# A recommendation tower: another order for the first batch's table loads, splits, index loads and marks

**Profiler page.** How to read it: one execution, slowest core, us unless ns; L and a number is a source line. 1 busy time by engine, 2 the same in 40 slices (tenths; PEclk the granted TensorE clock), 3 DMA queues, 4 the chain that set the end, 5 groups by cost and what they waited for, 6 DMA issues and landing times.

```text
span 438.0 us, 7961 instructions
## 1 busy us (share of the span) xinstructions
PE 353.8 (81%) x2800; PEld 331.2 (76%) x2800; DVE 272.7 (62%) x446; ACT 179.3 (41%) x280; POOL 295.0 (67%) x314
## 2 busy tenths in 40 slices
PE   0234549977799699996999789979899799978997
PEld 0134539967799699896889679979889688978976
DVE  3179259989836874858645983688385774594110
ACT  0211114821546227541736154623654173615833
POOL 5787713777777777777777777777777777777000
PEclk9998858998999889998999999999999899989999
DMA  3448422264313742255224632374226531462040
GB/s 121 106 142 229 166 44 42 67 147 100 66 50 76 151 97 59 66 130 120 62 54 98 151 73 54 69 160 93 55 60 139 112 65 50 105 148 55 7 112 5
DMA packets 56559, 40.58 MB, mean 93 GB/s; under 512 B 46222, under 2 KB 50302, under 8 KB 56542
## 3 DMA queue, kind: packets, MB, share of 16 engines
q0 software_dynamic: 9728, 19.94, 20.7%
q1 hardware_dynamic: 34654, 16.82, 14.2%
q10 hardware_dynamic: 12160, 3.59, 3.9%
HBM read 33.16 MB, written 7.17 MB: 92 GB/s over the span
## 4 chain that ended last, share of the span: by engine, by line
POOL 32%; PE 22%; DMA 16%; issue 15%; DVE 7%; SPq 4%; ACT 2%; POOLq 1%; DVEq 0%; ACTq 0%
POOL x L305 32%; DVE marks L371 6%; DMA x<-tbl,index_now 6%; PE ps_g L490 6%; DMA small_sb<-small 4%; PE ps_h L542 4%; PE ps_g L508 4%; PE ps_t L477 3%; DMA wide<-hot_scratch 2%; PE ps_h L577 2%; DMA hot_scratch<-hot_index 2%; SPq L253 1%; ACT prod_store L638 1%; PE ps_h L585 1%; DMA scratch<-prod_store 1%
## 5 line engine op out<-in xcount | busy, mean ns | idle before, releaser
L305 POOL DMA_INDIRECT x<-tbl,index_now x304 | 294.0, 967 | 109.7 <-issue 103.4
L371 DVE TENSOR_SCALAR marks<-wide,row_number 125x513 fp32r<-125x513 f16 (+1 forms) x272 | 159.2, 655 | 20.6 <-DMA wide<-hot_scratch 20.6
L414 DVE COPY x_t<-ps_t 128x512 f32<-128x512 f32 (+1 forms) x80 | 90.1, 1131 | 98.0 <-PE ps_t L477 97.9
L508 PE MATMUL ps_g<-marks,hot_hi 125*128 125x256 f32 x464 | 130.0, 314 | 17.4 <-DVE marks L371 11.4
L508 PE MATMUL ps_g<-marks,hot_lo 125*128 125x256 f32 x464 | 124.9, 303 | 0.0
L508 PEld LDWEIGHTS ps_g<-marks,hot_hi 125*128 125x128 f32 x464 | 99.3, 214 | 18.9 <-issue 17.9
L638 ACT COPY prod_store<-ps_g 108x432 f32<-108x432 f32 x128 | 102.6, 930 | 21.7 <-PE ps_g L490 21.5
L490 PE MATMUL ps_g<-x_t 128*108 128x108 f32 x1024 | 103.1, 259 | 2.2 <-ACT x_t L684 1.3
L490 PEld LDWEIGHTS ps_g<-x_t 128*108 128x108 f32 x1024 | 99.9, 175 | 4.0 <-ACT x_t L684 2.2
L477 PE MATMUL ps_t<-ident,x 128*128 128x128 f32 x304 | 51.7, 295 | 61.3 <-DMA x<-tbl,index_now 49.3
L508 PEld LDWEIGHTS ps_g<-marks,hot_lo 125*128 125x128 f32 x464 | 99.0, 213 | 0.0
(11 more groups left out here) (67 smaller groups left out, 149.5 us busy)
## 6 DMA issues: line engine op xcount, KB each, us to landing
scratch<-prod_store SPq DMA_DIRECT2D x32, 175.5 KB
x<-tbl,index_now POOLq DMA_INDIRECT x304, 2.6
wide<-hot_scratch ACTq DMA_DIRECT2D x24, 125.2 KB
prod_store<-tbl SPq DMA_DIRECT2D x6, 500.0 KB
mlp_store<-scratch SPq DMA_DIRECT2D x24, 117.0 KB
scratch<-prod_store SPq DMA_DIRECT2D x32, 42.2 KB
dense_new<-dense SPq DMA_DIRECT2D x8, 128.0 KB
mlp_store<-w_pair SPq DMA_DIRECT2D x1, 702.0 KB
```

The lines of the kernel that those rows point to most:

```text
L305: pool.indirect_dma_start(out=x[t][:, n, :], out_offset=None, in_=tables[n], in_offset=bass.IndirectOffsetOnAxis(ap=index_now[t][:, n:n + ...
L371: nc.vector.tensor_scalar(marks[u][:, c, :], wide[u % BUFFERS][:, :, 0:THIRD[u]], row_number[:, at:at + 1], None, ALU.is_equal).then_inc(m ...
L414: nc.vector.tensor_copy(x_t[t][:, :].rearrange("p (b n) -> p n b", n=N)[:, 1 + fs.start:1 + fs.stop, :], bank[:, 0:len(fs), :]).then_inc(x ...
L508: last = nc.tensor.matmul(bank[:, k * BATCH:(k + 1) * BATCH], part[:, at:at + D], marks[u][:, c, k * BATCH:(k + 1) * BATCH], start=(c == 0 ...
```

**Starting point.**

| | before |
|---|---|
| time, median of 3 runs (lowest to highest) | 439.23 us (439.07 to 439.67) |
| the profiled execution: its time, its span | 439.84 us, 438.0 us |
| GpSimd (POOL) busy, of it the gathers | 295.0 us (67%), 294.0 us in 304 gathers |
| TensorE (PE) busy | 353.8 us (81%) |
| VectorE (DVE) busy | 272.7 us (62%) |
| ScalarE (ACT) busy | 179.3 us (41%) |
| granted TensorE clock, mean | 0.949 |
| chain that ended last: GpSimd, TensorE, DMA, issue, VectorE | 32%, 22%, 16%, 15%, 7% |

**Reference program.**

```python
e = jnp.stack([tbl_0[ids[:, 0]], ..., tbl_25[ids[:, 25]]], axis=1)       # 2048 x 26 x 128
combined = jnp.concatenate([dense_features[:, None, :], e], axis=1)       # 27 vectors
interactions = jnp.einsum('bnd,bmd->bnm', combined, combined)
z = jnp.concatenate([dense_features, interactions[:, triu_i, triu_j]], axis=1)
h = jnp.concatenate([z, dense_features], axis=1)                          # 607 wide
h = jnp.maximum(h @ W_top1 + b_top1, 0.0)                                 # 512
h = jnp.maximum(h @ W_top2 + b_top2, 0.0)                                 # 256
y = h @ W_top3                                                            # 1
```

**Modification.** SyncE issues the table loads of units 0, 1, 3, 2 and the weight loads in one go, where it used to stop behind unit 0 until the indices had been written to the scratch and both `wide` buffers were filled. ScalarE issues the index write. ScalarE loads the indices of unit 2 after it has rounded the tables of unit 1, and those of unit 3 after the table of unit 3, so both come ahead of its wait on the weights, which stands behind the first batch. VectorE makes half of unit 0's marks before its first chunk copy and the other half after it. The marks of unit 3 and the split of unit 2 come in the second tile; the dense copy comes one chunk later.

```diff
--- before.py
+++ after.py
@@ -48,7 +48,7 @@
     COLS = [sum(HC[:h]) * D for h in range(HOT + 1)]
     UC = [HC[unit[0]] for unit in UNITS]
 
-    SPLIT_ORDER = [0, 3, 1, 2]
+    SPLIT_ORDER = [0, 1, 3, 2]
 
     SPLIT_BY = [sum(len(UNITS[v]) for v in SPLIT_ORDER[:SPLIT_ORDER.index(u) + 1]) for u in range(LOOKUPS)]
 
@@ -59,6 +59,7 @@
                      [[2], [3], [], [], []]]
     INDICES_AFTER = [[[], [2], [3], [], [0]],
                      [[], [1], [], [], []]]
+    INDICES_FIRST = {1: 2, 2: 3}
     LAYER1_AFTER, LAYER23_AFTER = 3, 4
 
     SPLIT_PAIRS_AFTER = (1, 2)
@@ -67,6 +68,8 @@
 
     MARKS_AFTER = [[[(1, 4, 8)], [], [], [(2, 0, 8)], [(3, 0, 10)]],
                    [[], [(0, 0, 4)], [(0, 4, 8)], [], [(1, 0, 4)]]]
+    FIRST_MARKS_AFTER = [[[(0, 4, 8)], [(1, 0, 8)], [], [], [(2, 0, 8)]], [[], [(3, 0, 10)], [], [], []]]
+    FIRST_SPLIT_AFTER = [[[0], [], [1], [3], []], [[2], [], [], [], []]]
     BUFFERS = 2
     THIRDS = 3
     THIRD = [-(-len(unit) * BATCH // THIRDS) for unit in UNITS]
@@ -252,15 +255,6 @@
                 for h in UNITS[u]:
                     sp.dma_start(hot_raw[h], hot_tables[h].rearrange("(p c) d -> p (c d)", c=HC[h])
                                  ).then_inc(hot_in[h], 16)
-                if u == SPLIT_ORDER[0]:
-
-                    sp.wait_ge(hot_index_ready, 1)
-                    sp.dma_start(hot_scratch[:, 0:BATCHES * HOT * BATCH].rearrange("o (r b) -> (o r) b", b=BATCH),
-                                 hot_index[:, :]).then_inc(hot_index_out, 16)
-                    sp.dma_start(hot_scratch[:, BATCHES * HOT * BATCH:], hot_index[0:1, 0:TAIL]
-                                 ).then_inc(hot_index_out, 16)
-                    for b in range(BUFFERS):
-                        sp.wait_ge(wide_in[b], 16)
             sp.dma_start(w_dense2, w_dense.rearrange("(a p) h -> p a h", a=2)).then_inc(weights_in, 16)
             sp.dma_start(w_pair_raw, w_pair.rearrange("p (k h) -> p k h", k=KP)).then_inc(weights_in, 16)
             sp.dma_start(w2_sb[:, :, :], w2.rearrange("p (c h) -> p c h", c=C1)).then_inc(weights_in, 16)
@@ -419,21 +413,18 @@
                 for t in range(SLOTS):
                     for q in range(CHUNKS):
                         take_chunk(i, t, q, first)
-                        if first and t == 0 and q == 0:
-                            split_tables(3)
-                        if first and t == 0 and q == 1:
-                            make_marks(0, 1, 0, UC[1], free=False)
-                        if first and t == 0 and q == 2:
-                            split_tables(1)
-                        if first and t == 0 and q == 3:
-                            split_tables(2)
+                        if first:
+                            for u, c0, c1 in FIRST_MARKS_AFTER[t][q]:
+                                make_marks(0, u, c0, c1, free=u >= BUFFERS)
+                            for u in FIRST_SPLIT_AFTER[t][q]:
+                                split_tables(u)
                         for u, c0, c1 in MARKS_AFTER[t][q]:
                             if t == 1 and u < BUFFERS:
                                 if not last:
                                     make_marks(i + 1, u, c0, c1)
-                            elif not (first and u == 1):
+                            elif not first:
                                 make_marks(i, u, c0, c1)
-                        if t == 0 and q == TAKE_DENSE_AFTER:
+                        if t == 0 and q == TAKE_DENSE_AFTER + first:
                             take_dense(i, first)
                         if not first and (t, q) == SPLIT_PAIRS_AFTER:
                             split_pairs(i - 1)
@@ -444,8 +435,7 @@
                     if not last:
                         hand_index(i + 1, t)
 
-            make_marks(0, 0, 0, UC[0], free=False)
-            split_tables(0)
+            make_marks(0, 0, 0, 4, free=False)
             take_batch(0, first=True)
             dve.wait_ge(weights_in, 64)
 
@@ -700,7 +690,8 @@
                             take_lookup(i, u)
                         for u in INDICES_AFTER[t][q]:
                             if u >= BUFFERS:
-                                load_indices(i, u)
+                                if not first:
+                                    load_indices(i, u)
                             elif not last:
                                 load_indices(i + 1, u)
                     if (t, q) == SPLIT_PAIRS_AFTER and not (isinstance(i, int) and i == 0):
@@ -714,17 +705,23 @@
                                 take_hidden(i - 1, k)
                             take_y(i - 1, isinstance(i, int) and i == 1)
 
+            act.wait_ge(hot_index_ready, 1)
+            act.dma_start(hot_scratch[:, 0:BATCHES * HOT * BATCH].rearrange("o (r b) -> (o r) b", b=BATCH),
+                          hot_index[:, :]).then_inc(hot_index_out, 16)
+            act.dma_start(hot_scratch[:, BATCHES * HOT * BATCH:], hot_index[0:1, 0:TAIL]).then_inc(hot_index_out, 16)
             act.wait_ge(hot_index_out, 32)
-            load_indices(0, 0)
-            load_indices(0, 1)
-
-            for h in [h for u in SPLIT_ORDER for h in UNITS[u]]:
-                act.wait_ge(hot_in[h], 16)
-                nc.scalar.copy(hot_hi[:, COLS[h]:COLS[h + 1]], hot_raw[h]).then_inc(hot_hi_ready, 1)
-            act.wait_ge(weights_in, 64)
+            for u in range(BUFFERS):
+                load_indices(0, u)
+            for k, v in enumerate(SPLIT_ORDER):
+                for h in UNITS[v]:
+                    act.wait_ge(hot_in[h], 16)
+                    nc.scalar.copy(hot_hi[:, COLS[h]:COLS[h + 1]], hot_raw[h]).then_inc(hot_hi_ready, 1)
+                if k in INDICES_FIRST:
+                    load_indices(0, INDICES_FIRST[k])
             slot(0, 0, products=False, mlp=False)
             act.wait_ge(hot_lo_ready, HOT)
             slot(0, 1, mlp=False)
+            act.wait_ge(weights_in, 64)
             slot(1, 0)
             slot(1, 1)
             with act.Fori(2, BATCHES - 1) as i:
```

**Predicted.** GpSimd's 304 gathers, one every 1.25 us, were taken to pace the kernel, with one large hole at the 39th. A net gain of 14.1 - 0.7 - 3 = about 10.5 us gave 428.7 us, range 424.8 to 434.5.

**Effect.** The edit cost 1.3% of the run time.

The changed kernel takes 445.08 us (median of 4 runs, 444.46 to 445.69) beside 439.45 us before (439.07 to 440.73): a ratio of 1.0128, 95% interval 1.0111 to 1.0145. The forecast was 428.7 us.

What follows compares the result with a forecast made beforehand.

Steps and rivals of the forecast that it cites:

- began some 14 us late: GpSimd's hole at the start of the second batch: the 39th gather begins at 71.42 instead of about 57.3, 14.1 us late.
- ScalarE's wait on the weights held the index load of unit 2: On ScalarE: unit 2's index load issued only at 56.06, once the weights had landed; VectorE's third hand-over, done at 70.1, stood behind.
- I put the first marks at 25: On VectorE: first marks start at 25, before 19.94, as the index write and read now run among the table loads.
- its other side: Slower case: bulk loads starve small index transfers, first marks at 40, fourth hand-over at 99, about 443 us; slower given 0.05.
- The 0.07 that it left in all for a kernel that is not faster: Chances given for the whole kernel's time: same 0.02 and slower 0.05, beside faster 0.93.
- About 33 us from the first marks to the third hand-over: VectorE's marks, splits, copies and a TensorE lookup, partly overlapping: estimated 33 us, putting the third hand-over at about 58.
- about 26 from there to the fourth: VectorE's next stretch, 14 us before, becomes about 26 with unit 2's split and unit 3's marks moved in: fourth hand-over at 84.
- The prediction counted 3 us for it: New GpSimd wait in the second batch: fourth hand-over at 84 while GpSimd wants it at 81.5, so 3 us come back.

**Why the prediction was wrong.**

**The main cause of the outcome: the index loads of the first batch were starved by the table and weight loads.** With all bulk loads (the tables and the weights, 4.46 MB behind the first two tables) issued in one go, the two small index loads of ScalarE, issued at 13 us, landed at 36.4 and 50.5 us; before, issued at 14.5, they had landed at 19.9 and 21.5. With SyncE's stop behind the first tables put back, and nothing else changed, the first marks started at 16.9 us and the kernel took 429.8 us instead of 445.1. That one part of the change costs 15.3 us. The rest of it gains 10.6 us against the kernel before (440.43 in that comparison, less 429.79). The difference is a loss of 4.7; the first comparison had measured 5.6, with the kernel before at 439.45.

**That the first gather of the second batch (the 39th) began some 14 us late, for VectorE's third hand-over of indices, and that nothing later would absorb what is won there: right.** With the stop put back this gather began at 58.9 instead of 71.4. The 58th, which waits for the fourth hand-over, began 10.2 us earlier than before (86.0 against 96.2), the last 10.1 us earlier, and the time fell by 10.6 us.

**That ScalarE's wait on the weights held the index load of unit 2 and so the third hand-over: right.** That wait alone, moved in the kernel before, gave 3.4 us. In the changed kernel the weights no longer stand in the chain that ended last.

**"I put the first marks at 25": this step failed.** It is the term of the sum that was mis-sized. They started at 36.5, 16.5 us later than before, not 5. The 5 us was a guess: the first index loads of the kernel before had run beside the gathers alone, and the prediction names no row with one beside the bulk loads. A rough size could have been had from the same trace. From 21.6 to 56 us the kernel before moves 4.46 MB of tables and weights on SyncE's queue, so they take some 34 us:

```profile
q1 hardware_dynamic: 1340, 4.46, 39.9%
```

Small loads that have to share with them may last about as long, and here the second lasted 37 us. The prediction had this case as its other side, with the marks at 40, the fourth hand-over at 99 and 443 us. The runs showed 36.5, 99.7 and 445.1. The 0.07 that it left in all for a kernel that is not faster was far too low for a term with no row under it.

With the stop put back the time, 429.8, came near the forecast of 428.7, but partly by luck: the marks started at 16.9 and not at 25, and from there to the third hand-over it took 40.6 us and not 33, since unit 2's index load now ran among the bulk loads and VectorE waited 9.3 us for it. The two errors nearly cancel.

**About 33 us from the first marks to the third hand-over, and about 26 from there to the fourth: sizes right.** In the changed kernel they are 35.2 (4.5 of it waiting for unit 1's index load) and 28.0; with only the weights held back, where VectorE waited for no index load on the way, the first is 30.0. The longer second stretch is the split of unit 2 and the marks of unit 3, which moved behind the hand-over. All that the change does besides letting the loads go costs about 4 us in the changed kernel, by the timeline mostly this order: with the loads in one go but the old order of work, the third hand-over was at the same place (71.6), the fourth 13.3 us behind it, and the kernel took 441.0 us, not 445.1. The prediction counted 3 us for it. It also let the 39th gather begin as soon as the hand-over came; in the traces it begins 1.3 us after the end of the hand-over, before the change as after it. Part of the second stretch is TensorE's clock. Before the lookup of unit 2 TensorE had been idle for 9.1 us; from 75 to 81 us the clock granted to it was 0.50, the 1.2 GHz level, and a pair of matmuls took 0.43 us, where at the end of the same lookup, from 81 us on at a granted clock of 1.00 (2.4 GHz), it took 0.24. By these spacings about 2.6 us of the lookup's 6.6 are due to the lower clock; that is an estimate.

**The way to +5.6 us, by GpSimd's gathers.** The third hand-over is 1.7 us later, and so is the 39th gather. It takes 2.76 us instead of 0.94, 1.8 more; it starts 0.4 us into a split by VectorE (see the last section). The 58th waits 2.0 us beyond the usual 0.30 for the fourth hand-over, and about 1.1 us of slow gathers that stood ahead of it now stand behind it: it begins 4.55 us late. (The profile names a transpose as what ended that wait, but the hand-over at 99.7 came just ahead of the gather.) With these the 77th is 5.5 us late (125.37 against 119.89) and the last 6.1 (410.60 against 404.52); where the last 0.6 arises was not followed.

**Why the same starvation cost 0.6 us in the kernel before and 15 to 16 in the changed one.** In the kernel before, the third hand-over waited for the weights anyway. With the loads in one go and nothing else changed, the first marks started 15.7 us later and the hand-over came only 1.6 us later: unit 1's index load, landed at 49.7, had merely taken the weights' place. The new order took the weights out of the way, and the index loads were next in line. One change opened the path on which the other did its harm.

How the small load is held up: in the 37.6 us until the second load had landed, 1061 packets of ScalarE's queue passed beside 1356 of SyncE's that are about ten times as large, where the quiet stretch of the kernel before passed 760 in 7.2 us. From 13 to 36.4 us there were 397 beside 961, from 36.4 to 42.7 almost one for one, 157 beside 156. From 49 to 50, with only 0.01 MB left on SyncE's queue, ScalarE's passed 194 in one microsecond, and the load landed at 50.5. The Trainium skill ("DMA: Bandwidth & Descriptors", section "Queues, rings and completion order") says that each DMA engine takes turns between the queues it has work for, and drains a whole packet before it switches. The counts from 36.4 us on are in line with that; those before it are less even. That the turns are the mechanism was not tested separately. What the runs show is that such a load takes 5 to 6 us with the bulk loads held, and 20 to 37 among them.

**What to carry to other kernels.**

A small load on the critical path has no fixed price: what it takes depends on what else is on its way. Try to issue the bulk loads behind it, not ahead, even if the bulk is on another engine's queue; here, to hold 4.46 MB of tables and weights until the first index loads had landed was 15 us better than to let them go at once. When a change moves a wait and also lets more transfers start, price each part in the other's presence. Where no row shows a small load among the large ones, let the range reach to the time that the bulk needs to drain (here some 34 us, and 37 were measured).

**What the runs showed of the hardware.**

A small load of 125 KB from ScalarE's queue, first marks less issue, took 4.8 us when SyncE's queue was held, 20 us among the tables and 23.5 us among tables and weights. That of unit 1, issued with it, took 6.0 us, about 29 us and 37.3 us. I had not expected a factor of five to six from what another engine's queue carries.

A gather that starts while VectorE makes a split (a subtraction that reads two SBUF operands) mostly takes longer on GpSimd, 1.3 to 3.2 us instead of 0.94. In the kernel before, first GpSimd and then VectorE:

```profile
25.19 3.16 POOL L305 DMA_INDIRECT x<-tbl,index_now  x1 [0.30 <-issue]
...
31.15 2.23 POOL L305 DMA_INDIRECT x<-tbl,index_now  x1 [0.30 <-issue]
...
39.93 1.76 POOL L305 DMA_INDIRECT x<-tbl,index_now  x1 [0.30 <-issue]
```

```profile
31.07 1.49 DVE L379 TENSOR_TENSOR hot_lo<-x_t,hot_hi 125x1280 fp32r<-125x1280 f32 x1 [2.46 <-ACT hot_hi L723]
...
39.65 2.42 DVE L379 TENSOR_TENSOR hot_lo<-prod_store,hot_hi 125x1024 fp32r<-125x1024 f32 x2
```

The first of them meets two splits that begin at 25.19 as well and together last 2.35 us. In all six traces every gather of over 1.2 us in the first 110 us begins during such a subtraction (of a table or of the weights) or up to 0.9 us ahead of it; the five that begin 0.5 to 0.9 us ahead begin during a cast of the weights from SBUF to SBUF, which may be what delays them. Not every subtraction delayed a gather (the one at 46.99 in the kernel before met one of 1.25 us that began at 47.00, and took 0.94), and gathers that met only marks, which read one tensor from SBUF, took 0.94. No run took a subtraction away to prove it. The Trainium skill ("SBUF — State Buffer", section "SBUF: two separate sides") says that VectorE and GpSimd share a pair of SBUF ports under an exclusive lock, which a VectorE operation with two SBUF inputs can hold against a GpSimd operation that reads SBUF. The traces are in line with that, with 2.76 us for the 39th gather of the changed kernel beside VectorE's splits of 2.36; that the lock is the cause is not shown.
